# A decoder layer on one core: a denser plan for the first batch's self-attention, and cross-attention maxima taken 18 slots ahead in place of 22

**Trace summary.** One profiled execution on the slowest core, in us unless ns is written; L12 is line 12 of the kernel. 1 busy time (PEld: TensorE's weight loads), 2 busy tenths in 40 slices (PEclk: granted clock), 3 DMA queues, 4 the chain that ended last, 5 costly groups with the idle time before them and its releaser, 6 DMA issues. The chain is left out here.

```text
span 1082.9 us, 23755 instructions
## 1 busy us (share of the span) xinstructions
PE 938.9 (87%) x8545; PEld 542.9 (50%) x8674; DVE 738.9 (68%) x1932; ACT 679.5 (63%) x1371; POOL 394.0 (36%) x551
## 2 busy tenths in 40 slices
PE   2557568999999999999999999999999999997593
PEld 1234335555655565556555655565556544443372
DVE  6022378677877787778777877788778888882353
ACT  1234335777777777776777778767876766676110
POOL 5445432452245324433443244324432210110155
PEclk9579799999999999999999999999999999999697
DMA  6484773376227632673276327641653111121320
GB/s 198 122 266 147 242 232 105 97 236 202 89 90 227 210 102 90 214 221 103 74 230 207 118 66 227 204 132 58 197 191 100 41 54 42 46 80 35 77 80 17
DMA packets 129751, 148.01 MB, mean 137 GB/s; under 512 B 13154, under 2 KB 115147, under 8 KB 127331
## 3 DMA queue, kind: packets, MB, share of 16 engines
q1 hardware_dynamic: 123555, 141.06, 41.6%
q10 hardware_dynamic: 4800, 3.42, 1.0%
q0 software_dynamic: 1280, 2.01, 0.5%
HBM read 91.28 MB, written 55.00 MB: 135 GB/s over the span
## 5 line engine op out<-in xcount | busy, mean ns | idle before, releaser
L911 DVE TENSOR_REDUCE mx<-bank 128x1 f32<-128x512 f32 x768 | 502.1, 686 | 134.1 <-PE bank L1105 107.0
L777 ACT ACTIVATE pr<-bank 128x512 f32<-128x512 f32 x832 | 469.1, 602 | 186.3 <-PE bank L1105 176.3
L1105 PE MATMUL bank<-qs,ks_raw 128*128 128x256 bf16 x1664 | 309.3, 273 | 14.1 <-issue 7.2
L1105 PE MATMUL bank<-ks_raw,qs 128*128 128x512 bf16 (+1 forms) x895 | 262.5, 330 | 16.2 <-DVE mx L911 12.1
L691 POOL TENSOR_TENSOR zp<-zp,smx 128x512 f32<-128x512 f32 x128 | 132.9, 1039 | 288.2 <-DVE smx L958 288.2
L1105 PE MATMUL bank<-pr,vb 128*9 128x256 f32 x3328 | 221.6, 380 | 1.7
L1105 PEld LDWEIGHTS bank<-qs,ks_raw 128*128 128x128 bf16 x1664 | 155.1, 98 | 107.6 <-ACT pr L777 23.6
L1105 PEld LDWEIGHTS bank<-ks_raw,qs 128*128 128x128 bf16 x1024 | 88.8, 97 | 149.9 <-DVE mx L911 113.8
L958 DVE CUSTOM_DVE_ANT_0 zp<-bank,bias_raw 128x256 f32<-128x256 f32 x256 | 97.8, 419 | 94.8 <-PE bank L1105 63.4
L1105 PEld LDWEIGHTS bank<-pr,vb 128*9 128x9 f32 x3328 | 68.9, 90 | 94.7 <-issue 37.9
L818 ACT ACTIVATE pT<-bank 128x512 f32<-128x512 f32 x128 | 76.8, 600 | 31.5 <-PE bank L1161 31.5
(11 more groups left out here) (181 smaller groups left out, 890.5 us busy)
## 6 DMA issues: line engine op xcount, KB each, us to landing
d_rel<-qe SPq DMA_DIRECT2D x128, 256.0 KB, 3.5
bias_raw<-d_rel SPq DMA_DIRECT2D x64, 512.0 KB, 4.6
ks_raw<-d_k SPq DMA_DIRECT2D x96, 300.8 KB
d_k<-kp SPq DMA_DIRECT2D x24, 401.0 KB, 5.2
ctxs<-in_ctx_dram SPq DMA_DIRECT2D x8, 768.0 KB, 5.3
sq<-d_sq SPq DMA_DIRECT2D x32, 144.0 KB
sk<-d_sk SPq DMA_DIRECT2D x96, 48.0 KB
qs<-d_q SPq DMA_DIRECT2D x32, 144.0 KB
```

What stands on the lines that cost most here:

```text
L777: nc.scalar.activation(pr[:, n % NPR, :], b_sc[n % 3][:, :], ACT.Exp, scale=SCALE).then_inc(s_ex, 1)
L911: nc.vector.tensor_reduce(mx4[:, h, st, c % NFC:c % NFC + 1], bank[:, 0:CH], AX, ALU.max).then_inc(s_mr, 1)
L1105: return nc.tensor.matmul(dst, lhsT, rhs, start=start, stop=stop, skip_group_check=shared)
```

**Old kernel.**

| what | before |
|---|---|
| time, median of 3 | 1084.06 us (1083.6 to 1085.9) |
| the profiled execution | 1085.02 us, span 1082.9 us |
| busy TensorE / VectorE / ScalarE / GpSimd | 938.9 / 738.9 / 679.5 / 394.0 us |
| TensorE busy in 200 to 400 us | 192.42 us |
| TensorE busy in 20 to 120 us, five stretches of 20 us | 9.30, 7.84, 14.15, 13.95, 13.72 us |
| pad and dispatch stores, issued on ScalarE's queue | 3.56 to 14.66 us (12 issues) |
| first relative scores on TensorE | 33.48 us |
| first store and first load of the relative scores | 42.68 and 50.08 us |
| store of the queries of cross-attention, batch 0 | 115.64 us |

**Task.**

```python
# self-attention with relative positions
q, k, v = heads(x @ Wq.T), heads(x @ Wk.T), heads(x @ Wv.T)
att_rel_pos = einsum('bhsd,pd->bhsp', q, pos_emb_k)
idx = clip(i[None, :] - i[:, None], -128, 127) % 256
att_pos = take_along_axis(att_rel_pos, idx, axis=3)
att = softmax((q @ k.T + att_pos + att_pos) / sqrt(8))
x = layernorm(x + (att @ v) @ Wp.T)
# cross-attention over ctx_1024 (1601 rows)
x = layernorm(x + (softmax((x Wq)(ctx Wk).T / sqrt(8)) @ (ctx Wv)) @ Wo)
# top-1 mixture of experts, capacity 320, experts W2 relu(W1 t)
x = layernorm(x + moe(x))
```

**Change tried.** Batch 0 gets a plan of its own: its heads stand one slot apart, and all its jobs up to the query store stand in slots -84 to -44. The relative scores of its odd quads have a second place in SBUF, the memory of the probabilities. The zeroing of the key stack goes from GpSimd to VectorE, the first split of queries and keys from VectorE to GpSimd, the stores of the pads and of the empty dispatch rows from ScalarE's queue to GpSimd's, and six of eight weight loads from SyncE's queue to ScalarE's; x and the context are loaded around the weights. The maxima are taken 18 slots ahead in place of 22 for all batches, their load is planned 2 slots after their transpose in place of 4, and the self-attention of the later batches is 102 slots ahead in place of 106, so it keeps its distance from the maxima.

```diff
-    LEAD = 22
+    LEAD = 18
-    AHEAD = 106
+    AHEAD = 102
...
+    def ahead_of_all(z):
+        b, k0 = 0, -AHEAD
+        for name in ("xT", "qk", "qksplit", "pads", "fills"):
+            at(z, name, b)
+        at(z + 1, "v", b)
+        at(z + 1, "sqstore", b)
+        at(z + 1, "estore", b)
+        at(z + 2, "sqload", b, 0)
+        at(z + 2, "eload", b)
+        for c in range(NCH):
+            at(z + 1 + c, "ctxT", b, c)
+            at(z + 2 + c, "kp", b, c)
+            at(z + 2 + c, "ksplit", b, c)
+            at(z + 6 + c // 2, "vp", b, c)
+        for g in range(NQ):
+            q0 = z + 8 + 4 * g
+            for i in range(QH):
+                at(q0 + i, "qe", b, g * QH + i)
+                at(q0 + 8 + i, "sc", b, g * QH + i)
+                at(q0 + 8 + i, "sub", b, g * QH + i)
+                at(q0 + 10 + i, "pt", b, g * QH + i)
+            if g:
+                at(z + 8 + 4 * (g - 1) + (0, 5, 5)[g - 1], "sqload", b, g)
+            at(q0 + 2, "relstore", b, 2 * g)
+            at(q0 + 4, "relstore", b, 2 * g + 1)
+            at(q0 + (7, 5, 4, 4)[g], "biasload", b, g)
+            at(q0 + 14, "pv", b, g)
+            if g % 2:
+                at(q0 + 15, "so", b, g // 2)
+        at(z + 26, "kstore", b)
+        at(z + 29, "onesload", b)
+        at(z + 36, "soT", b)
+        at(z + 36, "wp", b)
+        at(z + 36, "dev1", b)
+        at(z + 37, "norm1", b)
+        at(z + 38, "x1T", b)
+        at(z + 39, "cq", b)
+        at(z + 39, "qsplit", b)
+        at(z + 40, "qstore", b)
+        for g in range(NQ):
+            at(z + 30 if g == 0 else k0 + 68 + TT * g, "kload", b, g)
+            at(z + 41 if g == 0 else k0 + max(79, 69 + TT * g), "qload", b, g)
+
+    for b in range(B):
+        if b == 0:
+            ahead_of_all(-AHEAD + 18)
+        else:
+            ahead(b)
...
             m0 = SLOTS * b + TT * (g + 1) - LEAD
             at(m0, "mT", b, g)
             at(m0, "msplit", b, g)
-            at(m0 + 4, "mload", b, g)
+            at(m0 + 2, "mload", b, g)
...
+        qe_of = [[qe[:], qe[:]] for b in range(B)]
+        qe_of[0][1] = pr[:, 2:6, :].rearrange("p i s -> p (i s)").rearrange("p (t h s) -> p t h s", t=ST, h=QH)
...
# SyncE, before its jobs
-            for i, w in enumerate([*w_self, *w_cross]):
-                sp.dma_start(wraw[:, i, :], w).then_inc(s_win, 16)
-            sp.dma_start(wr[:], w_router).then_inc(s_win, 16)
+            load_x(0)
+            for i in range(2):
+                sp.dma_start(wraw[:, i, :], w_self[i]).then_inc(s_win, 16)
             sp.dma_start(posr[:], pos_emb.rearrange("(r p) d -> p r d", p=P)).then_inc(s_win, 16)
+            load_ctx(0)
...
# GpSimd
-            nc.gpsimd.memset(ks_raw[ZB:P, :].bitcast(f32), 0.0).then_inc(s_zk, 1)
...
-                if name == "qksplit" and b:
+                if name == "qksplit":
                     split_qk(pool, nc.gpsimd, b, rest[:])
+                if name == "pads":
+                    for g in range(NQ):
+                        pool.dma_start(d_rel[g, 0, :, :, S:RW], ...).then_inc(s_pad, 16)
+                        pool.dma_start(d_rel[g, 1, :, :, 0:RZ], ...).then_inc(s_pad, 16)
+                    for c in range(E * CAP // (5 * P)):
+                        pool.dma_start(d_disp[c * 5 * P:(c + 1) * 5 * P]..., empty[:]).then_inc(s_zero, 16)
...
# ScalarE
-            (the same twelve stores)
+            for i, w in enumerate([*w_self, *w_cross]):
+                if i >= 2:
+                    act.dma_start(wraw[:, i, :], w).then_inc(s_win, 16)
+            act.dma_start(wr[:], w_router).then_inc(s_win, 16)
...
+                if n == 0:
+                    for c in range(2):
+                        act.wait_ge(s_rel[1][c], 32 * 2)
+                    act.wait_ge(s_onesk, 16)
...
-                    wait_past(act, s_rel[(g - 1) % 2][i // 2], 32 * (2 * b + (g - 1) // 2 + 1))
-                    nc.scalar.copy(qe[:, :, i, :], ...).then_inc(done, 1)
+                    if b == 0:
+                        bp, gp = 0, g - 2
+                    elif g == 0 and b == 1:
+                        bp, gp = 0, NQ - 2
+                    else:
+                        bp, gp = (b, g - 1) if g else (b - 1, NQ - 1)
+                    if gp >= 0:
+                        act.wait_ge(s_rel[gp % 2][i // 2], 32 * (2 * bp + gp // 2 + 1))
+                    nc.scalar.copy(qe_of[b][g % 2][:, :, i, :], ...).then_inc(done, 1)
...
# VectorE
-                if name == "qksplit" and b == 0:
-                    split_qk(dve, nc.vector, b, first[:])
...
+                if name == "v" and b == 0:
+                    zero(ks_raw[ZB:P, :]).then_inc(s_zks, 1)
```

More of the change, by code:

```diff
@@ L64, in decoder_layer, with ahead @@
     QE0 = 13
-    for b in range(B):
+    def ahead(b):
         k0 = SLOTS * b - AHEAD
-        f0 = SLOTS * (b + 1)
         at(k0 - 28, "xload", b)
@@ L72, in decoder_layer @@
         at(k0 - 19, "qksplit", b)
-        if b == 0:
-            at(k0 - 19, "fills", b)
         at(k0 - 18, "v", b)
         at(k0 - 14, "sqstore", b)
-        if b == 0:
-            at(k0 - 14, "estore", b)
         for g in range(NQ):
             at(k0 - 10 + 9 * g, "sqload", b, g)
-            if b == 0 and g == 0:
-                at(k0 - 9, "eload", b)
         for c in range(NCH):
@@ L103, in decoder_layer @@
             at(k0 + max(79, 69 + TT * g), "qload", b, g)
-            m0 = SLOTS * b + TT * (g + 1) - LEAD
-            at(m0, "mT", b, g)
-            at(m0, "msplit", b, g)
-            at(m0 + 4, "mload", b, g)
-            if g % 2:
-                at(SLOTS * b + TT * (g + 1) + 1, "co", b, g // 2)
         at(k0 + 69, "soT", b)
@@ L117, in decoder_layer @@
         at(k0 + 75, "qstore", b)
+    def ahead_of_all(z):
[45 more added lines that the diff above has]
+            ahead(b)
+        f0 = SLOTS * (b + 1)
+        for g in range(NQ):
+            m0 = SLOTS * b + TT * (g + 1) - LEAD
+            at(m0, "mT", b, g)
+            at(m0, "msplit", b, g)
+            at(m0 + 2, "mload", b, g)
+            if g % 2:
+                at(SLOTS * b + TT * (g + 1) + 1, "co", b, g // 2)
         at(f0 + 2, "coT", b)
@@ L271, in decoder_layer @@
         pr = sb("pr", [P, NPR, 2 * S])
-        first = pr[:, 4, :]
+        qe_of[0][1] = pr[:, 2:6, :].rearrange("p i s -> p (i s)").rearrange("p (t h s) -> p t h s", t=ST, h=QH)
         ones_rows = pr[0:NP, 0:2].rearrange("p i s -> p (i s)").bitcast(bf16)[:, 0:TP]
@@ L278, in decoder_layer @@
         on = sb("on", [P, ST, 2, 2 * QH, HD])
+        first = ob[:, 0, :]
         oT = sb("oT", [P, S])
@@ L354, in decoder_layer @@
         s_zs = sem("self_stacks_zero_rows")
-        s_zk = sem("cross_stacks_zero_rows")
+        s_zk = sem("query_stack_zero_rows")
+        s_zks = sem("key_stack_zero_rows")
         s_x = [sem("x_loaded_even"), sem("x_loaded_odd")]
@@ L498, in load_table, with load_ones @@
                                  d_e[:, c].unsqueeze(1).to_broadcast([HD, NP, ST * S])).then_inc(s_est, 16)
+            def load_ones():
                 sp.wait_ge(s_ones, 1)
-                sp.wait_ge(s_zk, 2)
+                sp.wait_ge(s_zks, 1)
                 sp.dma_start(ks[KR:KM], ones_rows.unsqueeze(1).to_broadcast([NP, H, TP])).then_inc(s_onesk, 16)
@@ L542, in job @@
                     load_table()
+                if name == "onesload":
+                    load_ones()
                 if name == "sqstore":
@@ L565, in job @@
                         r0 = st * RZ
-                        sp.dma_start(d_rel[g, st, :, 2 * c:2 * c + 2, r0:r0 + S], qe[:, st, 2 * c:2 * c + 2, :]
+                        sp.dma_start(d_rel[g, st, :, 2 * c:2 * c + 2, r0:r0 + S],
+                                     qe_of[b][g % 2][:, st, 2 * c:2 * c + 2, :]
                                      ).then_inc(s_rel[g % 2][c], 16)
@@ L599, in job @@
                     wait_past(sp, s_pv, TT * (NQ * (b - 1) + arg + 1))
+                    if b == 0 and arg == 0:
+                        sp.wait_ge(s_zk, 1)
                     load_by_first(b, qs, d_q, slice(arg * QH, (arg + 1) * QH), s_ql[arg])
@@ L665, in _ @@
             pool.wait_ge(s_zk, 1)
-            nc.gpsimd.memset(ks_raw[ZB:P, :].bitcast(f32), 0.0).then_inc(s_zk, 1)
-            pool.wait_ge(s_zk, 2)
             steps = [0]
@@ L677, in job @@
             def job(name, b, arg):
-                if name == "qksplit" and b:
+                if name == "qksplit":
                     split_qk(pool, nc.gpsimd, b, rest[:])
+                if name == "pads":
+                    for g in range(NQ):
+                        pool.dma_start(d_rel[g, 0, :, :, S:RW],
+                                       zeros[:, 0:QH * (RW - S)].rearrange("p (h r) -> p h r", h=QH)
+                                       ).then_inc(s_pad, 16)
+                        pool.dma_start(d_rel[g, 1, :, :, 0:RZ],
+                                       zeros[:, 0:QH * RZ].rearrange("p (h r) -> p h r", h=QH)).then_inc(s_pad, 16)
```

(8 more changed lines are left out.)

**Outcome.** The edit cost 4.6% of the run time.

The changed kernel takes 1135.38 us (median of four runs, 1132.54 to 1137.49) against 1084.98 us for the kernel before, measured in the same runs: 4.6% slower, ratio 1.0461, interval 1.0432 to 1.0491. The profiled execution took 1135.09 us, its span is 1133.4 us, 50.5 us more than before.

A forecast was written before the change was run, and what follows sets the result against it. No engine was taken to bound the start, a chain of stores, loads and small steps; afterwards TensorE, at 2.04 us a slot. Sum: 1084 - 9 - 3 + 1 = 1073 us, range 1061 to 1083 us.

The forecast's parts named there:

- 3 us of gain less 1 us of loss: Attention's stretches and steady part: 7.1 + 4.2 - 8.2 = 3.1 us saved by shifting slots, 1 us lost to late maxima.
- 9 us of gain: Start, first batch's self-attention: summed saving of 9 us, from closer heads, second batch's key projections and moved stores.
- with the loads planned two slots earlier most should fit; I count 1 us lost: Maxima loads: 4 slots, 8.2 us, from transpose to first use, where they had 8; 1 us lost.
- The way to slower that I had named: Maxima 1 us too late in each of 32 quads, start saving only 5 us: 1108 us; no chance of its own.
- four slots fewer of each and four more at 2.04: Stretches before first attention and closing lose four slots each, four more at 2.04 us: 3.1 us saved.
- The two short stretches: Before the first attention, 39 us for 22 slots; closing one, 23 us; four slots fewer save 7.1 + 4.2 us.
- the heads packed closer save 9 to 10 us: First batch's sixteen heads: 43.3 us, 2.7 each, estimated to become 2.1 each, saving 9 to 10 us.
- the second batch's key projections follow the query store and cost 2 us net: Start: these projections, now after the query store, hide some of its trip but cost about 2 us net.
- GpSimd's pad stores delay the first relative scores, so the first bias add comes only 1 to 2 us earlier: Start: stores go ahead of GpSimd's key splits; first relative scores follow the second split; bias add 1 to 2 us earlier.

The follow-up runs named there:

- the leads alone: Kernel before with maxima 18 slots ahead (was 22), their load two slots after transpose (was four), self-attention 102 ahead (was 106), first batch's old plan: 1119.87 us, ratio 1.0322.
- the dense plan alone: Changed kernel with the distances of before: maxima 22 slots ahead, self-attention 106, maxima load four slots after the transpose: 1101.08 us, ratio 1.0150.

**Why the prediction was wrong.**

I forecast 1073 us, 11 us faster, and measured was 1135.4 us, 50 us slower. Two parts that run alone add up to it: the shorter leads cost 34.6 us, where I counted 3 us of gain less 1 us of loss, and the dense plan cost 15.9 us, where I counted 9 us of gain.

**The main cause: the shorter leads slow the steady part.** With the leads alone the kernel took 1119.9 us against 1085.2, and from the second to the last quad it took 813.9 us against 780.8, as with the whole change (814.5). The granted clock was 1.00 from 200 to 950 us in all of these kernels, so the clock is not the reason. Three pieces can be told apart by runs:
- Moving only the maxima to 18 slots ahead cost 11.1 us (1096.4 us).
- Moving the self-attention jobs by four slots as well put a bias load, that of the second quad two batches on, right in front of the maxima load of each batch's fourth quad in SyncE's queue. The bias load waits there for a store to land, and the maxima, which now had about 8 us from reduction to first exponential in place of 15 to 19, came late: TensorE waited 9.9 us for them in the steady part and 6.4 us at the first quad. Putting that bias load four slots later took the waits in the steady part down to 1.1 us and the kernel from 1119.9 to 1107.3 us, 13 to 15 us better.
- About 9 us remain, the ratio 1.0186 against 1.0103 (give or take 4 us), between that kernel and the one with only the maxima moved: the cost of the self-attention jobs standing on other slots of the quads. With the leads shortened and the units of each slot given their old counts the kernel took 1123.4 us, against 1119.9 with the new counts, so the counts are no remedy. What costs these 9 us stays open.

The Trainium skill ("DMA: Bandwidth & Descriptors", section "Anatomy of one DMA — SWDGE (gpsimd) path") says that DMA engines do not wait on semaphores; the issuing sequencer waits before it dispatches. By that rule one job that waits holds up the jobs behind it on the same engine. The section is about DMAs issued by GpSimd, and here SyncE issues, but the trace of the changed kernel agrees: SyncE waited 5.2 us for a store to land before it issued a bias load at 721.02 us, and maxima split by 717.95 us were loaded only behind that, from 721.98 us.

**Step "with the loads planned two slots earlier most should fit; I count 1 us lost": failed.** I had the row that showed the danger, a maxima load held up 4.2 us behind a bias load, and answered it with the load's number in the plan. But SyncE ran its jobs in the plan's order, each as soon as its own wait was over, and what counts is which job stands in front. The plan alone tells that: by its slot numbers, counted within a batch, the bias load stands at 33 and the maxima load at 36 in the changed kernel, at 29 and 36 with the maxima alone moved. In the second case the maxima loads went out 1.7 to 2.1 us after their maxima, in the mean of each of the four quads; in the first, with about 8 us of room, the held-up ones 6.3 to 7.8 us after, and landing came on top. In the changed kernel TensorE waited for maxima at seven of the 32 quads, 14.5 us together. The way to slower that I had named, maxima 1 us late in every quad, so had the right wait, but neither its places nor its cause.

**Step "four slots fewer of each and four more at 2.04": failed.** It took the pace of a slot as a property of TensorE that a new plan leaves alone. The two short stretches did shrink as forecast. With the maxima alone moved, the time from the first maximum to the first cross scores fell from 39.0 to 33.4 us and that from the last maximum to the last exponential from 25.6 to 20.2 us, 10.9 us together where I counted 11.3. But the first maximum came 5.3 us later (133.0 against 127.7 us), because four more slots of the second batch's jobs now stood before the first unit, and the stretch between took 14.5 us more (816.1 against 801.6 us), not 8.2: the pace itself moved. Batches 1 to 5 took 109.4 us each before, 110.4 with the maxima alone moved and 114.1 with both leads moved. TensorE was busy in nearly every slice and still was not the only bound: its waits of a few tenths for VectorE's reductions grew from 4.9 us before to 7.8 with both leads moved, between 200 and 950 us. The recorded waits do not tell all. In batches 2 to 4 the kernel with both leads moved took 14.8 us longer than before (344.3 against 329.5 us) with the same number of recorded matmuls, and TensorE's idle time rose by 8.5 us of it; the rest lies in matmul times, whose ends are modelled, and stays open.

**Step "the heads packed closer save 9 to 10 us": right in the mechanism, undone by a queue.** The query and key stacks of a quad have to be loaded before its relative scores. With these loads planned early, the heads took 34.7 us, 2.2 each, near the 2.1 I had estimated. In the change as made they took 51.2 us (50.80 to 101.97), because the stack loads of quads 2 and 3 (counted from 0) were planned behind bias loads that wait for stores; TensorE stood 14.65 and 11.79 us for them. Ahead of quad 3's stack load stood six stores of the second batch's stacks as well, which took from 71.1 to 75.0 us to issue. Moving these loads forward brought the kernel with the dense plan alone from 1101.1 to 1090.4 us, still 5.2 us over the kernel before.

**Step "the second batch's key projections follow the query store and cost 2 us net": mis-sized, 13.7 us.** From the query projection of batch 0 to the first maximum it took 27.8 us with the dense plan alone, 14.1 before: 13.7 us lost. Before, two turns of the context, two key projections and four relative scores of the second batch stood ahead of that query projection, among the first batch's last steps, and filled its waits, and the second batch's first bias load was issued at 114.4 us, ahead of the query store. In the new plan all of this comes behind the query projection and the query store, and still ahead of the first unit in TensorE's order. So I had priced only TensorE's work, and not the second batch's trip through DRAM, which now starts later too: in the kernel with the dense plan alone its first bias load went out at 131.5 us, VectorE added it at 137.7 us, and TensorE stood 5.1 us for that, and 2.9 us before it for a copy of relative scores that waited for a store to land. The query stack's load had gone out at 119.2 us. In this stretch the granted clock was 0.62, against 0.74 before. All this is read from the traces; no run undid it.

**Step "GpSimd's pad stores delay the first relative scores, so the first bias add comes only 1 to 2 us earlier": size off, harmless.** It came 5.5 us earlier, 50.8 against 56.3 us; the first relative scores came 4 us later (37.7 against 33.5 us), but four of them in a row.

**What to carry to other kernels.**

When a plan moves jobs on in-order queues, write out for every queue which job stands in front of each latency-bound one and what that job waits for, for the new offsets; room in slots says nothing if a waiting load stands ahead. A lead is worth its slots in the slack it gives: measure the path it covers with its queue, worst quad and not the mean, before shortening it. And packing one batch's chain closer also takes away the gaps in which the next batch's work was free, so count that work again where it lands.

**What the runs showed of the hardware.**

GpSimd issued the twelve pad and dispatch stores from 19.1 to 27.4 us, 8.3 us, no slower than ScalarE's queue in the kernel before (11.1 us). And where TensorE waited at the start, its granted clock was low too. A window of the changed kernel (third group of numbers from the end: granted clock):

```profile
60.00:80.00 20.00, 7.15 (x28) 3.72 (x27) 3.53 (x17) 3.55 (x6) 4.16 (x4) 0.50 0.45 139
```

The engine was busy 7.15 of these 20 us and was granted 0.50, the lower of its two levels, 1.2 GHz; in the kernel before, it was busy 14.15 us in the same stretch at a mean of 0.75. A pair of bf16 matmuls of 256 columns took 0.61 us there and 0.38 us at the upper level, a granted clock of 1.00.
